# One program block for a six-stage perceiver kernel, with group masks and memory products made once

### What is the reference?

```python
x = x + four_layers(layernorm(x), ctx_1024, itok)      # rmsnorm, rope self-attention (16 heads of 8),
                                                       # cross-attention to keys j <= itok (here j < 32), gated mlp
x = x + ternary(layernorm(x))       # u = z@U.T, v = z@V.T; q = sigmoid(u@v.T) for 16 factors of rank 64;
                                    # (q@v)@U + (q.T@u)@V, scaled by 0.03125
x = x + feed(layernorm(x))          # x@W.T + pooled@disha
x = x + context(ctx_1024, layernorm(x), mask)   # layernorm of 1601 rows, keys with rms norm, 2 heads,
                                                # masked softmax over 1601 + 64 keys, values, projection
x = x + self_attention(layernorm(x))            # rope, 16 heads, causal
x = x + experts(layernorm(x))                   # 8 experts of 512, mask of the two best, all 8 computed
```

### What was edited?

All blocks become one. Each engine has one queue over all stages, sorted by tables of places (`PLACES`) and PSUM is one tensor of eight banks whose use is planned in the order of the tensor queue (`PLACED`). A signal is shared by many pieces of one engine. Further:

- keys of the memory for two layers and values for all four are made by one matmul each, at the start;
- the values of self-attention are taken in two halves of 64 columns, and its scores on four groups of 32 rows; the masked copy of the queries falls away;
- the second form of the ternary factors comes from transposes of the first, not from another product;
- the two feed-forward weights are added first, then used in one matmul;
- the context's mask is one matmul for a group of up to four chunks, of 128 rows;
- rms norms move from VectorE to ScalarE, and experts work on pairs of tiles.

```diff
-B_Q, B_K, B_V, B_O = (i * P for i in range(4))
+B_Q, B_O = 0, P
...
-                nc.tensor.matmul(bank[:, 0:2 * KF], W[:, B_K:B_K + P], memT[:, 2 * t:2 * t + 2, :].rearrange("p b k -> p (b k)"),
-                                 start=True, stop=True)
-                for b in range(2):
-                    last = nc.tensor.matmul(bank[:, P + P * b:2 * P + P * b], mem4[:, 2 * t + b, :, :].rearrange("p i k -> p (i k)"),
-                                            W[:, B_V:B_V + P], start=True, stop=True)
+                for k in range(2):
+                    last = nc.tensor.matmul(bank[:, B * KF * k:B * KF * k + B * KF], wm[:, 0, 2 * i + k, :], columns(memT[:]), start=True, stop=True)
...
+                done(nc.tensor.matmul(bank, columns(mem4[:, i, :, :]), columns(wm[:, 1, :, :]), start=True, stop=True), p)
...
-                for g in range(2):
-                    for b in range(2):
-                        for p in range(2):
-                            rows, at = slice(64 * p, 64 * p + 64), 512 * p + 256 * g
-                            last = nc.tensor.matmul(bank[L * b:L * b + L, at:at + 256], q2[rows, t, g, L * b:L * b + L],
-                                                    kblk[rows, t, b, :, :], start=False, stop=True, skip_group_check=True)
+                for b in range(2):
+                    for r in range(4):
+                        rows = slice(32 * r, 32 * r + 32)
+                        last = nc.tensor.matmul(bank[L * b:L * b + L, 512 * r:512 * r + 256], qk[rows, g, 0, L * b:L * b + L],
+                                                kblk[g][rows, b, :, :].rearrange("p g q -> p (g q)"), start=False, stop=True,
+                                                skip_group_check=True, tile_position=(32 * r, L * b))
...
-                    last = nc.tensor.matmul(bank, hT[:, t, :], uvT[:, w, 512 * i:512 * i + 512], start=True, stop=True)
+                for j in range(8):
+                    last = nc.tensor.transpose(bank[:, P * j:P * j + P], ut[t][:, w, j, :], ident)
...
+                done(nc.tensor.matmul(bank[:, 0:P], hT[:, t, :], ffc[:], start=True, stop=True), p)
...
-                for j, c in enumerate(CG[g]):
-                    part = bank[:, P * j:P * j + P]
-                    nc.tensor.matmul(part, notm[:, P * c:P * c + P], sel[:, i, :], start=True, stop=True)
+                nc.tensor.matmul(bank[:, 0:w], notm[:, i, :], sel[:, P * CG[g][0]:P * CG[g][0] + w], start=True, stop=True)
...
+class Order:
+    def __init__(self, when, has, like):
+        self.queue = {e: sorted((when(p, i, g), p, i, g) for p, (ni, ng) in pieces.items() if has(p) for i in range(ni)
+                                for g in range(ng)) for e, pieces in PIECES.items()}
...
+        with nc.Block() as block:
+            @block.sync
+            def _(sp):
+                open_sp(sp)
+                either(sp, lambda: sp_few(sp), lambda: sp_whole(sp))
+
+            @block.tensor
+            def _(pe):
+                either(pe, lambda: queue(pe, pe_piece, FAST, "PE"), lambda: general(pe, pe_piece, "PE", pe_any))
```

More of the change, by code:

```diff
@@ L34 @@
 E = 8
+PAIRS = 2
 ds = bass.ds
@@ L55 @@
 CG = [range(c, min(c + 4, CT)) for c in range(0, CT, 4)]
[L60 to L73, removed]
-}
@@ L75 @@
[L75 to L83, removed]
-}
-COUNT = {"sc": 2, "pt": 1, "small": 2}
@@ L86 @@
[L86 to L93, removed]
+LAYERED, LAYERED5, TILED, BATCHED, GROUPED, EXPERT, PAIRED = (LAYERS, T), (LAYERS + 1, T), (T, 1), (B, 1), (B, 4), (E, PAIRS), (PAIRS, 1)
@@ new lines @@
+PLACED = {
+    "mem_kp": "54",
+    "mem_vp": "13136050",
+    "turn1": "21234404123122256067",
+    "project": "22436416327120056535",
+    "values": "07544224012032647025",
+    "causal": "40000404444444040000",
+    "turn": "64040422046426042244",
+    "weigh": "66640623032211732574",
+    "turn_o": "66670720232311732672",
+    "out": "46746720232311632676",
+    "turn2": "7666602131113302",
+    "qc": "5717602331102702",
+    "cmask": "2262004220044600",
+    "cturn": "5067332223304520",
+    "cweigh": "5067332123304520",
+    "cturn_o": "1066310603124620",
+    "cout": "1065340103115666",
+    "turn3": "1571002233146217",
+    "gate": "4262020420260202",
+    "down": "4457120420041261",
+    "m_turn": "0303",
+    "m_across0": "0660",
+    "m_across1": "4606",
+    "m_along0": "0666",
+    "m_along1": "4602",
+    "m_pairs0": "4200",
+    "m_pairs1": "2426",
+    "m_sums0": "4402",
+    "m_sums1": "2226",
+    "m_back": "1055",
+    "f_turn": "6240",
+    "f_mm": "6410",
+    "l_turn": "6463",
+    "l_qkv": "4403",
+    "q_turn": "1402",
+    "qk0": "1402",
+    "qk1": "4450",
+    "l_scores": "5666",
+    "bwv_p": "4",
+    "c_turn": "27002135761706545037362441645221",
+    "c_keys": "24025677671576545703232441615245",
+    "c_scores": "41032135427107064517304103610606",
+    "top_turn": "66046226",
+    "top_spread": "20615412",
+    "sum_ctx": "51500371",
+    "u_turn": "21705307",
+    "heads": "27645366",
+    "o_turn": "6676",
+    "o_project": "6603",
+    "e_turn": "0472",
+    "e_logits": "02",
+    "e_cho": "14",
+    "e_b2": "74",
+    "e_up": "2020420646620046",
+    "e_down": "2575644663622031",
+}
@@ L121 @@
[L121 to L194, removed]
@@ new lines, with last @@
+LAYER_PIECES = [p for pieces in PIECES.values() for p, n in pieces.items() if n in (LAYERED, LAYERED5)]
+class Order:
+    def __init__(self, when, has, like):
+        self.queue = {e: sorted((when(p, i, g), p, i, g) for p, (ni, ng) in pieces.items() if has(p) for i in range(ni)
+                                for g in range(ng)) for e, pieces in PIECES.items()}
+        self.count, self.bank, self.first = {}, {}, set()
+        for line in self.queue.values():
+            n, met = {}, set()
+            for _, p, i, g in line:
+                name = SIGNAL.get(p, p)
+                n[name] = self.count[p, i, g] = n.get(name, 0) + 1
+                if (p, i) not in met:
+                    met.add((p, i))
+                    self.first.add((p, i, g))
+        held = [None] * 8
+        for _, p, i, g in self.queue["PE"]:
+            if p in BANKS and (p not in ONE_BANK or (p, i, g) in self.first):
+                n, users = BANKS[p]
+                j = like(p, i)
+                at = int(PLACED[p][j if p in ONE_BANK else j * SHAPE[p][1] + g])
+                before = [held[at + k] for k in range(n)]
+                ends = [(f, i, k) for f in users.split() for k in (range(SHAPE[f][1]) if p in ("top_spread",) else [g if p not in ONE_BANK else 0])]
+                self.bank[p, i, g] = at, [b for k, b in enumerate(before) if b and b not in before[:k]]
+                for k in range(n):
+                    held[at + k] = ends
+    def last(self, p, i):
+        return max(self.count[p, i, g] for g in range(SHAPE[p][1]))
@@ new lines, with program @@
+FAST = Order(late, lambda p: True, lambda p, i: i)
+GENERAL = Order(apart, lambda p: p not in CROSS, lambda p, i: 1 if p in LAYER_PIECES and i < LAYERS else i)
+for l in range(LAYERS):
+    for t in range(T):
+        GENERAL.count["co", l, t] = T * (l + 1)
+def program(nc, x_in, seg_in, segq_in, ctx_in, ctxT_in, memT_in, wm_in, wa_in, bo_in, wb_in, wc_in, nf_in, trig_in, cf_in, cb_in,
+            iota_in, uvT_in, uv_in, ffw_in, xw_in, bout_in, eye2_in, mask_in, sel_in, gate_in, b2_in, we_in, out):
@@ new lines, in program @@
+        ffw = sb("ffw", [P, 2, D], F32, weights)
+        ffc = sb("ffc", [P, D], F32, weights)
+        qh = [sb(f"qh{i}", [P, 2, 2, 8, L], F32, weights) for i in range(2)]
+        weights.close()
+        weights = ctx.enter_context(ExitStack())
+        we = sb("we", [P, E, W_COLS], F32, weights)
+        weights.close()
+        region = ctx.enter_context(ExitStack())
+        sb("weights", [P, 2 * C * R + 2 * 8 * D + 3 * D + 8 * 8 * L], F32, region)
+        cx0 = sb("cx0", [P, CT, D], F32, region)
@@ new lines, in program @@
+        kcT = sb("kcT", [P, LAYERS, B, KF], F32, layers)
+        kcblk = sb("kcblk", [P, B, 8, KF], F32, layers)
+        vcblk = sb("vcblk", [P, B, LAYERS, 4, 4, 9], F32, layers)
+        wb = [sb(f"wb{i}", [P, B_COLS], F32, layers) for i in range(2)]
+        wc = [sb(f"wc{i}", [P, C_COLS], F32, layers) for i in range(2)]
+        nf = sb("nf", [P, D], F32, layers)
+        cmask = sb("cmask", [P, B * L], BF16, layers)
+        layers.close()
+        later = region.enter_context(ExitStack())
@@ new lines, in program @@
+        xh = [xh0] + [sb(f"xh{i}", [P, CT, D + 2], F32, later) for i in (1, 2)]
+        xw = sb("xw", [P, X_COLS], F32, later)
+        xnT += [sb(f"xnT{i}", [P, 512], F32, later) for i in (1, 2)]
+        ones = sb("ones", [P, P], F32, later)
+        notm = sb("notm", [P, B, P], BF16, later)
+        mraw = sb("mraw", [P, B * P], U8, later)
+        sel = sb("sel", [P, CT * P], BF16, later)
+        kss = sb("kss", [P, 4 * B, 8], F32, later)
+        rk = sb("rk", [P, 4 * B, 8], F32, later)
@@ new lines, in program @@
```

(242 more changed lines are left out.)

2520 lines of the change are left out of this document (1225 added, 1295 removed), and 13 rows, old and new, of the table PLACES.

### Where does the old version spend its time?

The page is one execution under the profiler, slowest core; times in us unless marked ns, Lnnn a source line. Parts: engine busy times, 40 slices in busy tenths (PEclk is TensorE's granted clock), DMA queues, the critical chain, the costliest instruction groups (busy, mean ns, idle before and its releaser), DMA issues. The chain is left out here.

```text
span 650.8 us, 13787 instructions
## 1 busy us (share of the span) xinstructions
PE 546.3 (84%) x5334; PEld 430.4 (66%) x5334; DVE 370.4 (57%) x957; ACT 232.9 (36%) x544; POOL 263.1 (40%) x350
## 2 busy tenths in 40 slices
PE   0899998999999984999748998889898965859997
PEld 0666966876776683677736787668686754636676
DVE  4566576666667662555543767665654653734332
ACT  1356456545635641322213433223222321432210
POOL 3561364156146212055524576936739312400000
PEclk9999999999999996999867989595777976978999
DMA  5601011010710003001110001011000000000000
GB/s 173 231 2 30 18 50 30 17 50 2 249 43 1 3 3 133 3 7 47 53 52 1 1 1 51 1 51 52 1 1 1 1 0 3 1 1 1 0 2 17
DMA packets 8648, 22.51 MB, mean 35 GB/s; under 512 B 1248, under 2 KB 4216, under 8 KB 8320
## 3 DMA queue, kind: packets, MB, share of 16 engines
q1 hardware_dynamic: 8576, 21.54, 9.9%
HBM read 21.28 MB, written 0.26 MB: 33 GB/s over the span
## 5 line engine op out<-in xcount | busy, mean ns | idle before, releaser
L823 POOL TENSOR_TENSOR rstd<-ss,par 128x1 f32<-128x1 f32 x52 | 28.7, 551 | 97.4 <-ACT sq L675 97.3
L1212 PE MATMUL sc<-rope,pr 128*128 128x128 f32 x208 | 59.4, 373 | 0.0
L1426 POOL TENSOR_TENSOR rk<-rk,par 128x8 f32<-128x8 f32 (+1 forms) x32 | 45.7, 1429 | 2.7
L1212 PEld LDWEIGHTS sc<-rope,pr 128*128 128x128 f32 x208 | 36.6, 221 | 8.4
L1349 DVE TENSOR_TENSOR sd<-sc,rk 128x512 f32<-128x512 f32 (+1 forms) x32 | 18.9, 591 | 39.6 <-PE sc L1212 15.8
L1284 ACT ACTIVATE pr<-pt 128x512 f32<-128x512 f32 (+1 forms) x32 | 16.5, 516 | 60.6 <-PE pt L1201 60.5
L1227 PE MATMUL pt<-xh,sd 128*128 128x130 f32 x208 | 33.6, 323 | 1.5 <-ACT sd L1288 1.5
L1201 PE MATMUL pt<-xw,pr 128*128 128x128 f32 x208 | 34.8, 314 | 0.0
L692 ACT ACTIVATE pr<-sd 128x1024 f32<-128x1024 f32 (+1 forms) x36 | 31.2, 867 | 8.5 <-DVE sd L770 7.2
L1227 PEld LDWEIGHTS pt<-xh,sd 128*128 128x128 f32 x208 | 31.9, 237 | 2.3 <-issue 2.1
L1201 PEld LDWEIGHTS pt<-xw,pr 128*128 128x128 f32 x208 | 31.1, 224 | 1.8 <-issue 0.4
(11 more groups left out here) (255 smaller groups left out, 1376.2 us busy)
## 6 DMA issues: line engine op xcount, KB each, us to landing
cx<-ctx_in SPq DMA_DIRECT2D x8, 768.0 KB
we<-we_in SPq DMA_DIRECT2D x8, 514.0 KB, 8.6
wc<-wc_in SPq DMA_DIRECT2D x4, 768.5 KB, 6.2
wa<-wa_in SPq DMA_DIRECT2D x5, 387.0 KB, 3.0
wb<-wb_in SPq DMA_DIRECT2D x4, 256.5 KB, 4.1
uvT<-uvT_in SPq DMA_DIRECT2D x1, 1024.0 KB, 4.8
uv<-uv_in SPq DMA_DIRECT2D x1, 1024.0 KB, 6.8
xw<-xw_in SPq DMA_DIRECT2D x1, 323.0 KB
```

What stands on the lines that cost most here:

```text
L823: nc.gpsimd.tensor_tensor(rstd[:, t:t + 1], ss[:, t:t + 1], par[:, 1:2], ALU.pow).then_inc(s[piece], 1)
L1212: last = nc.tensor.matmul(part, xnT[n % 3][:, P * j:P * j + P], qp[:, i, :, :].rearrange("p h q -> p (h q)"), start=False, stop=True, skip ...
L1426: nc.gpsimd.tensor_tensor(rk[:, n, 0:2 * w], rk[:, n, 0:2 * w], par[:, 1:2].to_broadcast([P, 2 * w]), ALU.pow).then_inc(xm[piece], 1)
```

### How long did it take before?

| what | value |
| --- | --- |
| median of 3 runs | 650.45 us (647.74 to 652.47) |
| profiled execution, span | 650.8 us |
| PE busy | 546.3 us (84%), 5334 instructions |
| PE weight loads busy | 430.4 us (66%) |
| VectorE, GpSimd, ScalarE busy | 370.4, 263.1, 232.9 us |
| DMA | 22.51 MB, mean 35 GB/s |

### What did the forecast say?

TensorE was taken to bound the kernel, busy 546 of 651 us. Work of -52 us leaves 494, half the idle time adds 52 for 546, and 5 us of clock gives 541 us, between 508 and 580.

### What happened to the run time?

Run time went down by 18.9%.

The kernel after takes 526.27 us (median; 524.66 to 529.43), the kernel before 651.46 us in the same comparison: a ratio of 0.811 with a 95% interval of 0.805 to 0.817. The forecast was 541 us.

A forecast was written before the change was run, and what follows sets the result against it.

The forecast's parts named there:

- Idle time halves: TensorE over all stages: each stage begins under the end of the one before, so 52 of 104 us idle stay.
- The clock gives back 5 us: TensorE's granted clock, 0.50 where it starved: fewer gaps may give some back, counted as 5 us.
- Work taken from TensorE is time taken: TensorE's work over the whole kernel: about -52 us, from 546 to 494, added to the idle time saved.
- The mask's price: Long-context attention: one mask matmul per group leaves 32 of 104, masks from 25.0 to 12 us.
- the term of 34 us: Long-context attention: masks from 25.0 to 12 us and scores from 59.4 to near 38, about -34 us.
- Turning the factors: Ternary factors: turning them instead of projecting them again costs 3 us.
- The memory products: Keys and values of the memory, made once with wide columns: should save about 9 us.
- Values, scores and the single feed-forward product: Values of half the columns, scores on four row groups, one feed-forward matmul: save perhaps 12 us.
- The strongest way to the other side: In-order queues: one late VectorE or GpSimd result holds TensorE, idle doubles to 208 us, near 700 us; slower: chance 0.03.
- the idle half of the sum: TensorE's idle time at the opening and stage borders: half of 104 us kept, 52 us.
- the work half: TensorE's work from masks, scores, memory, values, feed-forward and factors: about -52 us, from 546 to 494.

### Why the prediction came out nearly right

The main cause of the gain of about 124 us is the mixing of stages in one queue per engine. With the order of the stages put back, and all other parts of the change kept, the kernel takes 629.9 us instead of 526.3. Between the two traces, 101 us apart, it is all TensorE: 64 us of idle time (120.4 against 56.8) and 37 us of the same products at a lower granted clock (0.872 against 0.951). The 103.6 us hold up to 26 us that the undone self-attention loses against the old kernel's (63 us against 37), so mixing is worth 78 to 104 us; the rest of the gain is owed to the other parts of the change, the lighter work among them. Mixing acts at every border: with the last self-attention and the experts alone put back in turn the kernel took 584.2 us, 58 more (up to 26 of them the loss just named), with the borders behind the layers and the messages put back 569.0 us, 43 more.

- **Idle time halves: right.** The forecast kept 52 of 104 us, because each stage can begin under the end of the one before; it is 56.8. With the stages in turn, in the same single block and with the same pool of PSUM banks, TensorE idles outside the last self-attention for 94 us, as in the old kernel (95), so it is the mixing.
- **The clock gives back 5 us: too small.** The same products took 37 us more at the lower clock when the stages were put in turn. Three groups of context products that the change leaves alone fell from 34.8, 33.6 and 21.0 us to 28.7, 30.7 and 18.3, which is 11.7 us by itself; in the old kernel the context stage ran at a granted clock of 0.80. Where the last self-attention runs alone, it has 37 us of products in 63 us, at a granted clock of 0.58 (time partly at 1.2, partly at 2.4 GHz). The Trainium skill says in "TensorE: Matmul & The Clock Gate", Part 1, that the clock is set by how busy the engine has been of late. This trace agrees in part: the clock is 1.00 for the 37 us in which messages fill the last layer. But the busy share of a stage does not tell its clock: in the old kernel TensorE was busy for 85% of the opening and layers and for 85% of the context, at 0.99 and 0.80, and from 410 to 422 us it was busy throughout at 0.50, behind 4 us in which it had been busy for 0.88 us.
- **Work taken from TensorE is time taken: wrong for the old order.** The prediction added -52 us of work to -52 us of idle time as if the two were separate. The group mask put alone into the old kernel took 33.6 us of TensorE's busy time, but only about 10 us of time (637.6 against 647.9); the rest became waiting, in part for GpSimd's normalised rows. In the new order such work counts in full: masks of 16 rows put back for each chunk, against masks of 128 rows, cost 24.2 us of busy time and 23.9 us of time. It is not the mixing alone that makes it count. With the stages in turn the context stage takes 175 us, against 212 in the old kernel and 200 in the old kernel with the group mask, with as much idle time as in the old one (34 against 33 us); what in the new order within the stage does it stays open.
- **The mask's price was put on the wrong thing.** The prediction counted products, 32 for 104. With 104 masks again, but of 128 rows, the kernel takes 525.6 us, no more than with 32; with 104 masks of 16 rows it takes 549.5. What costs is going from 128 rows to a few and back, about 0.25 us for each chunk (0.58 against 0.33 us from mask to mask at full clock). That the term of 34 us was met by 33.6 is in part luck: the prediction added up the rows of scores and masks, 59.4 and 25.0 us, whose records overlap in time, and put the scores at 38 us behind the change, where they showed 29.9 in the old kernel with the group mask (the masks 11.4, for 12). The Trainium skill's "TensorEngine Tiling (Array Packing)", Key Properties, says that a change of tiling mode drains TensorE. The two timelines agree with that: between products of 128 rows the next weights are loaded 0.11 us ahead, at a change of row count the load starts only with its product. That the 16-row mask is run in another mode is not itself seen in a trace.
- **Turning the factors: wrong sign.** It was put at +3 us. The 64 transposes cost 8.1 us, the 16 wide products that they replace 15.0. A float32 product shows as two instructions and a transpose as one; if the transposes are priced like 64 products of their shape (17.7 us in the layers), they come out 3 us dearer, which fits the term.
- **The memory products: -9 us expected, about -5 measured** (18.0 to 13.1 us). The columns stayed the same, only pieces and weights became fewer. Values, scores and the single feed-forward product gave about 15 us (values 14.0 to 9.1, scores 21.9 to 14.2, feed-forward 3.8 to 1.6) where 12 were put.
- **The strongest way to the other side did not come.** One fixed interleaved order could have held TensorE up. Its longest single wait is 9.6 us, in the opening, for the memory's weights.

So the idle half of the sum was about right (47.7 us fewer for 52), and the work half too small: TensorE's busy time fell by 75.5 us where 57 were put, the clock included. The one error took back a part of the other. Within the work some errors cancelled too: too little for clock and transposes, too much for the memory. And that all of this work would come off the time was assumed; in the old order most of the masks' part did not.

### What carries over to other kernels?

In a chain of stages that leave the main engine waiting in different places, laying the stages over each other can be worth more than removing work: here 78 to 104 of 124 us. What removed work is worth depends on the order it stands in: in this kernel 34 us less work on TensorE gave 10 us in the old order, while 24 us gave 24 in the new one. Ahead of pricing work by busy time, look whether the stage waits for something else when that work is gone. Where a narrow product stands between wide ones, try to fill its rows up with zeros before merging products: here the rows alone were worth 24 us in the new order, and merging 104 masks into 32 nothing more.

### What was not expected of the hardware?

A product of 16 rows between products of 128 rows cost about 0.25 us more at full clock than the same product filled to 128 rows (0.58 against 0.33 us for a mask and its scores), although it multiplies less; the 104 of them are worth 24 us of 526. Between products of 128 rows the weights of the mask were loaded 0.11 us ahead of it, under the product before; at a change of row count the load started only together with its product. And 72 more masks of full rows cost no time that could be measured (525.55 against 526.27 us).
